# A transposed-attention layer with a depthwise convolution: the order of one block's work on TensorE, ScalarE and VectorE

## The diff under test

In `image` on TensorE the order within a block becomes: 1x1 products, band products, projection, nine taps, and then the transposes and Gram products of the block before. The projection takes PSUM banks 2 and 3 and, for its last 64 channels, bank 4 of the band products; the nine taps take banks 0 and 1. ScalarE copies the nine taps ahead of the transposed tiles. VectorE does five taps of all three tiles, the residual with its statistics, and then the other three taps; at an image's end six taps are done ahead of one norm and two behind the norms.

```diff
@@ -166,7 +166,7 @@
         def y_banks(s, alone):
 
 
-            return (4 * s, 4 * s + 2) if alone else (0, 2)
+            return (4 * s, 4 * s + 2) if alone else (2, T4O)
         PA, PB, PC = 0, 3, 6
 
 
@@ -681,27 +681,27 @@
 
                     act.wait_ge(d3_ready, b * NBLK + j * 2 + (s + 1))
                     ge(act, v_stored[s], (b * HB + j) * 48)
-                    nc.scalar.activation(acc[:, s, 3, :].rearrange("p (a n) -> p a n", a=2), ps[:, 2:4, :], ACT.Copy).then_inc(d3_evac, 1)
+                    nc.scalar.activation(acc[:, s, 3, :].rearrange("p (a n) -> p a n", a=2), ps[:, 0:2, :], ACT.Copy).then_inc(d3_evac, 1)
 
                 step(0, 0, True, False)
                 d3_evac_of(0, 0)
                 step(0, 1, False, False)
+                d3_evac_of(0, 1)
                 evac_transposed(0, 0, True)
-                d3_evac_of(0, 1)
                 with hinted(act, 1, HB - 1) as j:
                     step(j, 0, False, False)
+                    d3_evac_of(j, 0)
                     evac_transposed(j - 1, 1, False)
-                    d3_evac_of(j, 0)
                     step(j, 1, False, False)
+                    d3_evac_of(j, 1)
                     evac_transposed(j, 0, False)
-                    d3_evac_of(j, 1)
                 J = HB - 1
                 step(J, 0, False, False)
+                d3_evac_of(J, 0)
                 evac_transposed(J - 1, 1, False)
-                d3_evac_of(J, 0)
                 step(J, 1, False, True)
+                d3_evac_of(J, 1)
                 evac_transposed(J, 0, False)
-                d3_evac_of(J, 1)
                 if has_y:
                     group_sqrt(gy, b - 1)
                     stats_out(b - 1)
@@ -821,7 +821,7 @@
                 pe.wait_ge(v_loaded[s], (b * HB + j) * 48 + 48)
                 pe.wait_ge(A["pt"], b + 1)
                 if seq is not None:
-                    pe.wait_ge(evac_done, seq + 5)
+                    pe.wait_ge(evac_done, seq + 4)
                 elif not (isinstance(j, int) and j == 0):
                     pe.wait_ge(yb_done, n16 - 1)
                 for h in range(2):
@@ -831,7 +831,7 @@
                     last = mm(ps[:, ya + h, :], pt_b[r, 0:CA], vb[r, s, :], start=False)
                 last.then_inc(ya_ready, 1)
                 if seq is not None:
-                    pe.wait_ge(d3_evac, n16 + (NBLK + 1))
+                    pe.wait_ge(t4_evac, n16 + (NBLK + 1))
                 for h in range(2):
                     mm(ps[CB * h:CB * h + CB, yb, :], pt_a[:, CA:C], va[:, s, h * HALF:h * HALF + HALF], stop=False)
                 for h in range(2):
@@ -886,11 +886,11 @@
                         t = 4 if k == 0 else k - 1
                         cs = k % 2
                         ge(pe, evac_done, seq + max(k - 1, 0))
-                        if k == 1:
+                        if k == 0:
                             ge(pe, d3_evac, n16)
-                        if has_y and k < 2 and not (isinstance(j, int) and j == 0 and s == 0):
-
-                            ge(pe, ya_done if k == 0 else yb_done, n16 - NBLK)
+                        if has_y and k == 1 and not (isinstance(j, int) and j == 0 and s == 0):
+
+                            ge(pe, ya_done, n16 - NBLK)
 
                         def wide(first):
                             for h in range(2):
@@ -935,7 +935,7 @@
                             k = slice(64 * r, 64 * r + 64)
                             for h in range(2):
                                 o = 64 * (r ^ h)
-                                last = mm(ps[o:o + 64, 2 + h, :], taps3[k, tap, :],
+                                last = mm(ps[o:o + 64, h, :], taps3[k, tap, :],
                                           pbuf[k, s, 3, dy + 4 * h:dy + 4 * h + 4, dx:dx + W], start=tap == 0, stop=tap == 8)
                     last.then_inc(d3_ready, 1)
 
@@ -944,6 +944,8 @@
                     seq = b * 81 + j * 10 + (5 * s + 1)
                     pe.wait_ge(evac_done, seq + 1)
                     ge(pe, t4_evac, n16)
+                    if has_y and not (isinstance(j, int) and j == 0 and s == 0):
+                        ge(pe, yb_done, n16 - NBLK)
                     pe.wait_ge(bias_ready, b1)
                     for k in range(6):
                         dx, blk = k % 3, k // 3
@@ -985,23 +987,23 @@
                         attn_proj(b - 1)
                     conv_tile4(j, s)
 
-                step(0, 0)
-                def proj_of_last(j, s):
-                    taps_of_3(j, s)
+                def proj_and_3(j, s):
                     if has_y:
                         proj(b - 1, j, s, b * 81 + j * 10 + (5 * s + 1))
-
-                proj_of_last(0, 0)
+                    taps_of_3(j, s)
+
+                step(0, 0)
+                proj_and_3(0, 0)
                 step(0, 1)
+                proj_and_3(0, 1)
                 tg(0, 0, True)
-                proj_of_last(0, 1)
                 with hinted(pe, 1, HB) as j:
                     step(j, 0)
+                    proj_and_3(j, 0)
                     tg(j - 1, 1, False)
-                    proj_of_last(j, 0)
                     step(j, 1)
+                    proj_and_3(j, 1)
                     tg(j, 0, False)
-                    proj_of_last(j, 1)
                 pe.wait_ge(t4_evac, b1 * NBLK)
                 if has_y:
                     group_norm(gy, b - 1)
@@ -1190,23 +1192,21 @@
                 x_stats(0, j, 1)
             x_norm(0)
 
-            def conv_tiles(b, j, s, tiles):
+            def conv_taps(b, j, s, n0, n1):
 
                 tb = b * (NBLK * ND) + j * (2 * ND) + ND * s
                 chain = (b * NBLK + j * 2 + s) * (ND * 8)
-                k = 8 * tiles[0]
-                for n, tap in enumerate(TAPS):
-                    dy, dx = tap // 3, tap % 3
-                    for t in tiles:
+                for n in range(n0, n1):
+                    dy, dx = TAPS[n] // 3, TAPS[n] % 3
+                    for t in range(ND):
                         if n == 0:
                             dve.wait_ge(tap_done, tb + t + 1)
                         else:
-                            dve.wait_ge(dw_chain, chain + (k + 1 - len(tiles)))
+                            dve.wait_ge(dw_chain, chain + (ND * n + t + 1 - ND))
                         a = acc[:, s, t, :].rearrange("p (r w) -> p r w", w=W)
                         nc.vector.scalar_tensor_tensor(out=a, in0=pbuf[:, s, t, dy:dy + RB, dx:dx + W],
-                                                       scalar=dwc[:, t, tap:tap + 1], in1=a,
+                                                       scalar=dwc[:, t, TAPS[n]:TAPS[n] + 1], in1=a,
                                                        op0=ALU.mult, op1=ALU.add).then_inc(dw_chain, 1)
-                        k += 1
 
             def then(i, name, b):
                 i.then_inc(A[name], 1)
@@ -1257,25 +1257,25 @@
             def image(b, has_y, has_next):
                 def turn(j, s, last=False):
                     first = has_y and isinstance(j, int) and j == 0 and s == 0
-                    if first or last:
-                        conv_tiles(b, j, s, (0, 1))
-                        if first:
-                            attn_copy(b - 1)
-                            conv_tiles(b, j, s, (2,))
+                    if first:
+                        conv_taps(b, j, s, 0, 2)
+                        attn_copy(b - 1)
+                        conv_taps(b, j, s, 2, 5)
+                    else:
+                        conv_taps(b, j, s, 0, 5)
+                    if has_y:
+                        proj(b - 1, j, s, False)
+                    if last:
+                        if has_next:
+                            x_stats(b + 1, j, s)
+                        conv_taps(b, j, s, 5, 6)
                         if has_y:
-                            proj(b - 1, j, s, False)
-                        if last:
-                            if has_next:
-                                x_stats(b + 1, j, s)
-                            if has_y:
-                                y_norm(b - 1)
-                            if has_next:
-                                x_norm(b + 1)
-                            conv_tiles(b, j, s, (2,))
+                            y_norm(b - 1)
+                        if has_next:
+                            x_norm(b + 1)
+                        conv_taps(b, j, s, 6, 8)
                     else:
-                        conv_tiles(b, j, s, (0, 1, 2))
-                        if has_y:
-                            proj(b - 1, j, s, False)
+                        conv_taps(b, j, s, 5, 8)
                     if has_next and not last:
                         x_stats(b + 1, j, s)
```

## What the kernel has to compute

```python
qkv = jnp.einsum('oc,bchw->bohw', w_qkv, x)                 # x is group-normalised
qkv = jax.lax.conv_general_dilated(qkv, w_dw, window_strides=(1, 1), padding=((1, 1), (1, 1)), dimension_numbers=('NCHW', 'OIHW', 'NCHW'), feature_group_count=3 * c)
q, k, v = jnp.split(qkv, 3, axis=1)
...
q = _f_normalize(_custom_normalize(q))
k = _f_normalize(_custom_normalize(k))
attn = jnp.einsum('bhcn,bhdn->bhcd', q, k) * temperature
attn = jax.nn.softmax(attn, axis=-1)
out = jnp.einsum('bhcd,bhdn->bhcn', attn, v)
out = out.reshape(b, c, h, w)
out = jnp.einsum('oc,bchw->bohw', w_proj, out)
```

## The kernel as it stood

| | before |
|---|---|
| time, median of 3 (lowest to highest) | 10336.9 us (10335.2 to 10345.98) |
| profiled execution, its span | 10341.21 us, 10339.4 us |
| busy: TensorE / VectorE / ScalarE / GpSimd | 9554.7 / 8890.7 / 6161.9 / 1675.6 us |
| VectorE's taps | 3072 of 1279 ns, 3717.1 us |
| the nine-tap products | 9216, 1018.7 us |
| ScalarE's qkt copies | 1024 of 491 ns |
| ScalarE's copy of the nine taps | 128 of 1024 ns |
| granted TensorE clock, mean | 0.97 |

### One profiled run, no edit

The page is one execution under the profiler, slowest core; times in us unless marked ns, Lnnn a source line. Parts: engine busy times, 40 slices in busy tenths (PEclk is TensorE's granted clock), DMA queues, the critical chain, the costliest instruction groups (busy, mean ns, idle before and its releaser), DMA issues. The chain is left out here.

```text
span 10339.4 us, 212674 instructions
## 1 busy us (share of the span) xinstructions
PE 9554.7 (92%) x73648; PEld 4523.5 (44%) x73648; DVE 8890.7 (86%) x8728; ACT 6161.9 (60%) x6368; POOL 1675.6 (16%) x1275
## 2 busy tenths in 40 slices
PE   6999989999899899898997499999999999999999
PEld 3544444444444444444443144444444444444443
DVE  6878868778788688787775599999999999999999
ACT  2434333333334334343342199999999999999998
POOL 0000000000000000000000033333333333333333
PEclk9999989999999899899998699999999999999999
DMA  3235545455455455454444544444444444444444
GB/s 103 64 85 163 152 123 156 136 144 149 123 156 161 120 149 158 121 161 122 129 146 151 183 117 118 118 119 120 116 117 119 117 119 120 117 118 119 117 119 107
DMA packets 719861, 1331.61 MB, mean 129 GB/s; under 512 B 106800, under 2 KB 457152, under 8 KB 719120
## 3 DMA queue, kind: packets, MB, share of 16 engines
q1 hardware_dynamic: 717392, 1322.55, 47.4%
q10 hardware_dynamic: 1792, 0.01, 0.0%
q0 software_dynamic: 64, 0.07, 0.0%
HBM read 817.67 MB, written 504.57 MB: 128 GB/s over the span
## 5 line engine op out<-in xcount | busy, mean ns | idle before, releaser
L1206 DVE SCALAR_TENSOR_TENSOR acc<-pbuf,dwc,acc 128x1024 f32<-128x1024 f32 x3072 | 3717.1, 1279 | 742.8 <-ACT acc L666 738.9
L802 PE MATMUL ps<-t0b,w 64*64 64x456 f32 x10656 | 2240.0, 549 | 314.7 <-ACT t0b L735 243.7
L802 PE MATMUL ps<-zb,w3h 64*64 64x456 f32 x10656 | 2224.8, 550 | 0.0
L802 PE MATMUL ps<-zb,w 64*64 64x456 f32 x10656 | 2213.6, 543 | 0.0
L802 PE MATMUL ps<-t2b,w3t 64*64 64x456 f32 x10656 | 2187.7, 543 | 0.0
L1390 DVE SCALAR_TENSOR_TENSOR zb<-t1b,cur,zb 128x1368 f32<-128x1368 f32 x888 | 1632.2, 1838 | 0.0
L1384 DVE SCALAR_TENSOR_TENSOR zb<-xr,cur,ps 128x1368 f32<-128x1368 f32 x888 | 1449.9, 1633 | 124.9 <-PE ps L802 100.5
L802 PEld LDWEIGHTS ps<-t0b,w 64*64 64x64 f32 x10656 | 824.3, 133 | 1584.4 <-issue 1584.4
L751 ACT ACTIVATE t2b<-ps,cur 128x1368 f32<-128x1368 f32 x888 | 1244.0, 1401 | 315.9 <-PE ps L802 314.7
L735 ACT ACTIVATE t0b<-xr,cur 128x1368 f32<-128x1368 f32 x888 | 1346.2, 1516 | 72.5 <-POOL w3t L557 72.5
L802 PEld LDWEIGHTS ps<-zb,w 64*64 64x64 f32 x10656 | 900.1, 133 | 1069.2 <-issue 1068.5
(11 more groups left out here) (164 smaller groups left out, 10102.5 us busy)
## 6 DMA issues: line engine op xcount, KB each, us to landing
xr<-x_scratch SPq DMA_DIRECT2D x740, 342.0 KB, 4.9
x_scratch<-yxa SPq DMA_DIRECT2D x112, 1536.0 KB, 5.8
x_scratch<-yxb SPq DMA_DIRECT2D x224, 384.0 KB, 7.2
sxa<-in_x_dram SPq DMA_DIRECT2D x128, 512.0 KB, 5.6
v_scratch<-acc SPq DMA_DIRECT2D x512, 128.0 KB, 2.6
yxa<-in_x_dram SPq DMA_DIRECT2D x128, 512.0 KB, 6.5
va<-v_scratch SPq DMA_DIRECT2D x128, 512.0 KB, 7.4
xd<-x_scratch SPq DMA_DIRECT2D x740, 85.5 KB
```

Source lines behind the costliest of these rows:

```text
L802: return nc.tensor.matmul(o, l, r, start=start, stop=stop, **kw)
L1206: nc.vector.scalar_tensor_tensor(out=a, in0=pbuf[:, s, t, dy:dy + RB, dx:dx + W], scalar=dwc[:, t, tap:tap + 1], in1=a, op0=ALU.mult, op1= ...
```

## On the chip

Run time went down by 1.3%.

| | before | after |
|---|---|---|
| time, median (lowest to highest) | 10339.09 us (10335.2 to 10345.98) | 10205.58 us (10203.61 to 10220.97) |
| span of the profiled execution | 10339.4 us | 10204.4 us |
| start of layer 1's tables (the end of layer 0) | 5812.3 us | 5681.4 us |
| the rest, layer 1 | 4527.1 us | 4523.0 us |
| ScalarE's wait before the nine-tap copy, sum | 1134.2 us | 1456.9 us |

The ratio is 0.9873 with a 95% interval of 0.9856 to 0.989: the change makes the kernel 133.5 us faster. Of the 135.0 us between the two profiled executions, 130.9 lie in layer 0, the layer that was changed. The work is the same: VectorE's taps took 3716.6 us in all, against 3717.1.

The account below looks back on a forecast made before the run. The prediction took TensorE to set the pace in the changed stage. Terms of +45, -68, -52 and +10 us summed to -65 us; with some taken off the gain for new product successions it gave 10,284 us, range 10,235 to 10,335.

Parts of the forecast that it names:

- the seams: Between images: TensorE's waits at an image's end and start shrink, 9.4 and 7.5 us in seven images, -68 and -52 us.
- freeing it from the residual: Steady block: the next 1x1 product no longer needs the residual out of its banks, about 0.1 us saved per block.
- the longer copy ahead of the first qkt copy: Steady block: a 1.02 us ScalarE copy replaces the 0.60 us one, so TensorE waits 0.43 us more per block.
- this cost adds up to 45 us over 128 blocks: Steady blocks: the longer wait less the saving from the residual, 0.35 us in each of 128 blocks, +45 us.
- changed successions of products: TensorE: new successions of product shapes may cost a tenth of a microsecond each, so some was taken off the gain.
- the residual in the middle of the taps: Image's end: VectorE arrives about when TensorE does; some 7 us of the 8.23 us wait go.
- 10 us for loads: Image's start: the first projection comes 8 us earlier and may wait for its loads, +10 us.
- The way to the other side: qkt wait grows by the whole 1.02 us copy, seams stay load-bound: +115 - 70, about 10,380 us; slower 0.07.

## Looking back

### Why the gain was foreseen but was more than twice as large

**Main cause.** The kernel became 133.5 us faster because of the seams between images. There TensorE had waited 8.23 us for VectorE's residual and statistics before the first norm product, and 5.35 us for the residual before the second block of the next image. The first wait shrank to 0.67 us and the second to 1.24 us (for another engine, ScalarE), two of eight taps behind the norms went, and the products behind both waits ran at full clock instead of half. Seven intervals from one image's Gram copy to the next are 133.3 us shorter in the traces, 19.0 us each. With only the last block's order on TensorE and ScalarE put back the kernel took 10280.3 us, 74.8 more than the changed one; with only VectorE's order put back 10294.2 us, 88.6 more. The PSUM banks stayed as changed in both, so these losses are due to the orders. They do not add up to the gain (163 together), since each mixture has a cost that neither kernel has. With the old order on TensorE, VectorE does three taps between the late residual and the norm, and TensorE waits 11.15 us there. With the old order on VectorE, the early projection waits 6.83 us for attention weights that are copied late; at the image's end the early projection alone was enough, and TensorE's first norm product waited for nothing.

**Right: in a steady block TensorE sets the pace, and freeing it from the residual yields next to nothing.** TensorE was busy 276.4 of 280 us. The projection's last group took 1.15 us to the next product where 1.01 is its time without the residual behind it, so the old wait was 0.14 us; the forecast had 0.1. The block took 40.15 us before and 40.13 after, and stayed there with VectorE's residual put back behind all taps.

**Right: the longer copy ahead of the first qkt copy costs TensorE about 0.43 us.** The wait went from 0.41 to 0.50 us up to 0.73 to 0.81. The first image, which has no projection, shows the cost almost bare: 35.02 to 35.48 us per block. With that copy moved behind the first two qkt copies the block fell from 40.13 to 39.69 us, in the first image from 35.48 to 35.05, layer 0 by 49.0 us and the kernel's time to 10166.3 us.

**Wrong: that this cost adds up to 45 us over 128 blocks.** This step failed: the term was +0.35 us for each of 128 blocks, and it measured +0.46 in the first image's blocks and -0.02 in all others, a few microseconds in sum. (The forecast's own 0.43 less 0.1 is 0.33, which would be 42 us.) The prediction allowed for changed successions of products only as a loss; they saved 0.27 us in each block with a projection, and with the 0.14 us of the old wait that cancels the copy's cost. In the timeline the projection's last two pairs and the first nine-tap products stand side by side (starts 3018.15 and 3018.17, 3018.63 and 3018.65). From the projection's last group to the transposes are 8.73 us, where the nine taps and that group had taken 7.89 and 1.15 apart: 0.31 us less, of it 0.14 the old wait and 0.17 the overlap. The projection's first group behind the band products takes 1.81 us instead of 1.91. With the nine taps put ahead of the projection the wait for the qkt copy fell to 0.33 us and the block nevertheless only to 40.05 us (the kernel's time was 10207.3 us): these 0.27 to 0.28 us were lost again, and the nine taps behind the band products cost 0.1 more. This error is about 40 us of the 78 between the forecast of 10,284 us and the time.

The Trainium skill, TensorE: Matmul & The Clock Gate, Part 3, section "The mechanism", says that tiles at different positions of the array can hold different weights and overlap in time. By that rule products of 64x64 tiles of two different groups may overlap where their positions differ, and the trace agrees (starts 0.02 us apart).

**Right in kind, too small: the seams.** The forecast was 9.4 us for an image's end and 7.5 for its start. In the seam read closely the end gave 7.45 + 1.62 + 3.26 = 12.3 us, the start 5.30 + 2.76 = 8.1. Two pieces were missing. The first norm's products ran at 0.35 us instead of 0.56, at a granted clock of 1.00 instead of 0.50, TensorE having idled 0.67 us before them and not 8.23: 1.6 us. And the eight taps of one tile had taken 10.52 us, 1.32 each, while the six that are left go in turn over three tiles and take 7.26 us, 1.21 each: 3.3 us instead of 2.6. The mean over the seven seams was 19.0 us against 16.9 forecast, an error of 15 us in all.

**Wrong in its reason: the residual in the middle of the taps brings VectorE there in time.** In an image's last block the residual already stood behind 16 of the 24 taps before the change, and now stands behind 15. With it put back behind the 16, and the projection early, TensorE had no wait before the first norm product at all. It is the early projection that lets VectorE start its residual without the old wait of 10.34 us. What VectorE's new order gave at the seams is the early copy of the attention weights and the two taps fewer behind the norms; the forecast named only the second.

**Wrong: 10 us for loads that the earlier projection would wait for.** No projection waited for its loads within the images; in both traces such waits stand only behind the last image. The 12 us that the forecast took off the gain for changed successions had the wrong sign as well. With the two errors above, 40 and 15 us, these are nearly all of the 78.

**The way to the other side** that was named (the wait grows by the whole copy of 1.02 us, the seams stay bound by loads) did not come: the wait grew by some 0.3 us, and the seams shrank.

### What to carry to other kernels

Read a pipelined loop and the seams between its rounds apart: here the loop was bound by one engine's work and gained next to nothing from being freed of another engine, while a handover at the end of each image made that engine wait twice, and moving the handover ahead was worth 19 us a seam. When a chain of engine to engine is cut short by an early product, look at everything that product needs: with the old order on VectorE the early projection waited 6.83 us for weights that were copied late. When several orders are changed at once, put each back alone: here the wait at an image's end was taken away by one of them only. When a bound engine's work is reordered, count what each new neighbour costs or saves, in both directions, and ask which copy another engine now makes first: moving one 1.02 us copy was worth 0.44 us a block.

### What the runs showed of the hardware

- Products of 64x64 tiles from two different groups run side by side where one group ends and the next begins: 8.73 us for what takes 8.90 us apart.
- A float32 group of four products of 128x128 by 512 columns takes 1.91 to 1.92 us to the next group behind 64x64 tiles and 1.81 us behind products of its own shape.
- A chain of VectorE taps (128x1024 float32) on one tile, each waiting for the one before, costs 1.32 us each (eight in 10.52); in turn over two or three tiles 1.20 us (15 in 18.03 us, nine in 10.84).
- After 8.23 us of idle TensorE ran the first norm's products at 0.56 us with a granted clock of 0.50 (1.2 GHz), and after 11.15 us of idle, with the last block's old order, at 0.55 to 0.57; after 0.67 us of idle it ran them at 0.35 us with a granted clock of 1.00 (2.4 GHz). Behind the old wait of 5.35 us the next products took 1.97 us instead of 1.08, at a granted clock of 0.50. A wait that falls away at such a place gives back more than itself: there 4.1 us of waiting went, and 2.76 us more in the block behind it.
